# Attention with a two-expert feed-forward: another order of a unit's work on four engines, and the values' transfers cut by group

**Profiler page.** One profiled execution on the slowest core, in us unless ns is written; L12 is line 12 of the kernel. 1 busy time (PEld: TensorE's weight loads), 2 busy tenths in 40 slices (PEclk: granted clock), 3 DMA queues, 4 the chain that ended last, 5 costly groups with the idle time before them and its releaser, 6 DMA issues. The chain is left out here.

```text
span 561.2 us, 12836 instructions
## 1 busy us (share of the span) xinstructions
PE 472.5 (84%) x2919; PEld 355.4 (63%) x2920; DVE 427.5 (76%) x1319; ACT 352.7 (63%) x886; POOL 308.3 (55%) x296
## 2 busy tenths in 40 slices
PE   4588888888888888667979999999999999992892
PEld 2244434343333344337979999999999999992330
DVE  0589999999999999986667777777777777770595
ACT  1658888887888888834525555555555555552287
POOL 0000566666666666676766666666666665664021
PEclk9989999999999999976979999999999999997797
DMA  3844666666655554323422222222222222212895
GB/s 124 207 105 141 173 190 177 189 172 195 179 149 145 149 144 131 87 67 123 112 71 76 78 79 83 78 76 80 76 77 77 75 77 69 80 47 67 294 358 180
DMA packets 52909, 70.96 MB, mean 126 GB/s; under 512 B 8431, under 2 KB 31092, under 8 KB 52880
## 3 DMA queue, kind: packets, MB, share of 16 engines
q1 hardware_dynamic: 44240, 53.64, 33.6%
q0 software_dynamic: 8640, 17.00, 9.7%
HBM read 44.03 MB, written 27.49 MB: 127 GB/s over the span
## 5 line engine op out<-in xcount | busy, mean ns | idle before, releaser
L429 POOL DMA_INDIRECT expert_rows<-yres,slot x128 | 149.9, 1171 | 125.8 <-issue 95.1
L444 POOL DMA_INDIRECT expert_out<-yo,fdst x142 | 150.2, 1058 | 86.3 <-ACT yo L632 62.4
L832 PE MATMUL ps<-w2s,kv 128*128 x1136 | 140.9, 278 | 0.0
L832 PEld LDWEIGHTS ps<-w2s,kv 128*128 128x128 f32 x1136 | 135.4, 195 | 0.0
L817 PE MATMUL ps<-xb,state_r 128*128 128x256 f32 x852 | 119.3, 290 | 5.5 <-issue 3.3
L817 PEld LDWEIGHTS ps<-xb,state_r 128*128 128x128 f32 x852 | 107.0, 194 | 5.9 <-issue 5.9
L680 PE MATMUL ps<-xs,wx 128*128 128x512 f32 x160 | 82.6, 620 | 25.6 <-ACT vs L492 24.3
L632 ACT ACTIVATE yo<-ps,fw 128x128 f32<-128x128 f32 x142 | 44.5, 365 | 92.7 <-DVE fdst L1190 39.7
L620 ACT ACTIVATE kv<-ps 128x512 f32<-128x512 f32 x142 | 84.9, 598 | 22.3 <-PE ps L817 9.9
L913 DVE TENSOR_TENSOR_SCAN state<-dec,kv 128x512 f32<-128x512 f32 x64 | 75.9, 1209 | 0.0
L716 PE MATMUL ps<-state,others_c 128*128 128x512 f32 x128 | 67.0, 645 | 9.1 <-DVE state L923 8.8
(11 more groups left out here) (124 smaller groups left out, 581.8 us busy)
## 6 DMA issues: line engine op xcount, KB each, us to landing
kv<-values SPq DMA_DIRECT2D x64, 256.0 KB, 4.6
xl<-expert_rows SPq DMA_DIRECT2D x71, 131.0 KB, 2.1
xs<-x SPq DMA_DIRECT2D x16, 256.0 KB, 4.5
values<-vs SPq DMA_DIRECT2D x16, 256.0 KB, 2.0
state<-expert_out SPq DMA_DIRECT2D x16, 256.0 KB, 4.6
w1s<-expert_out SPq DMA_DIRECT2D x16, 256.0 KB, 5.0
out<-yres SPq DMA_DIRECT2D x16, 256.0 KB, 3.1
expert_out<-yo,fdst POOLq DMA_INDIRECT x142, 2.3
```

Of the source, the lines that this page charges most:

```text
L429: pool.indirect_dma_start(out=rows, out_offset=bass.IndirectOffsetOnAxis(ap=slot[:, s % 2, m:m + 1], axis=0), in_=yres[:, s * TL + t, :], ...
L444: pool.indirect_dma_start(out=ybuf, out_offset=bass.IndirectOffsetOnAxis(ap=fdst[:, s.of(RB), t:t + 1], axis=0), in_=yo[:, s.of(RB), t, :] ...
L832: mm = nc.tensor.matmul(ps[:, 5 + s.par, t * P:(t + 1) * P], hb[:, s.par, f, t * P:(t + 1) * P], w2s[:, bass.ds(e, 1), f, :].rearrange("p ...
```

**Timings so far.**

| | before |
|---|---|
| time, median of 3 | 563.58 us |
| profiled execution: its own time | 563.09 us |
| profiled execution: span | 561.2 us |
| busy: PE, VectorE, ScalarE, GpSimd | 472.5, 427.5, 352.7, 308.3 us |
| 98 to 126 us: PE, VectorE, ScalarE, GpSimd busy of 28 us | 22.69, 25.66, 22.62, 19.10 us |
| 266 to 520 us (experts): PE, VectorE, ScalarE, GpSimd busy of 254 us | 239.05, 174.85, 134.79, 159.01 us |

**Computes.**

```python
q, k, kg, v = heads(x @ Wq), heads(x @ Wk) * SCALE, heads(x @ Wg1 @ Wg2), heads(x @ Wv)
g = exp(log_sigmoid(kg) / 16)
state = state * g[..., None] + k[..., :, None] * v[..., None, :]   # along the 256 tokens
o = einsum('bhd,bhde->bhe', q, state)                               # in each step
o = (o - mean(o)) * rsqrt(var(o) + 1e-5)                            # per head
x = layernorm(x + (silu(x @ Wg + bg) * o) @ Wo)
w, sel = top_k(x @ gate_w.T, 2)                                     # softmax over the two
x = layernorm(x + sum of w * (silu(x @ w1[e]) @ w2[e]) for e in sel)
```

**Change tried.** The variances' matmul of unit s - 1 moves ahead of the queries and the keys of s + 1; on ScalarE `copy_v` moves ahead of `layer_apply`, `head_root` ahead of `copy_k`, and `row_fields` and `copy_q` to other places; on VectorE the fourth `keys_values` moves ahead of the scans, and the ranking and the places of s - 1 and s - 2 stand elsewhere. The four transfers that spread the values carry one group of all 128 rows each, where each carried all four groups of 32 rows; each group has a semaphore of its own.

```diff
-        v_out, v_in = sem("v_out"), [sem("v_in0"), sem("v_in1")]
+        v_out, v_in = sem("v_out"), [[sem(f"v_in{u}{g}") for g in range(G)] for u in range(2)]
...
-                wait(sp, v_in[s.par], s.half * (DK * 16))
+                wait(sp, kv_sb, (s.n - 1) * G)
                 sp.dma_start(values_at[s.par], vs[:]).then_inc(v_out, 16)
                 sp.wait_ge(v_out, (s.n + 1) * 16)
                 wait(sp, scan_sb, (s.n - 1) * G)
-                for k in range(DK):
-                    sp.dma_start(kv[k * 2 * H:(k + 1) * 2 * H, s.par], vrows[s.par]).then_inc(v_in[s.par], 16)
+                for g in range(G):
+                    sp.dma_start(kv[:, s.par, g, :], vrows[s.par, :, g].unsqueeze(0).to_broadcast([DK, 2 * H, UNIT])
+                                 ).then_inc(v_in[s.par][g], 16)
...
@@ ScalarE
                 decay_exp(s, k)
-                row_fields(s - 2, k2)
                 square(s - 1, k1)
+                copy_v(s + 1, kn)
                 layer_apply(s - 2, k2)
-                copy_v(s + 1, kn)
+                head_root(s - 1, k1)
                 copy_k(s + 1, kn)
-                head_root(s - 1, k1)
                 gates(s, k)
                 softplus_in(s + 1, kn)
+                row_fields(s - 2, k2)
                 squares(s - 1, k1, 2)
                 softplus_exp(s + 1, kn)
+                copy_q(s + 1, kn)
                 softplus_ln(s + 1, kn)
                 squares(s - 1, k1, 0)
-                copy_q(s + 1, kn)
                 layer_root(s - 1, k1)
...
@@ TensorE
                 values(s + 1, kn)
-                keys(s + 1, kn)
                 variances(s - 1, k1)
                 queries(s + 1, kn)
+                keys(s + 1, kn)
                 decays(s + 1, kn)
-                residual(s - 1, k1)
...
                 positions(s - 2, k2)
+                residual(s - 1, k1)
                 project_o(s - 1, k1)
+                heads(s, k, 0)
                 gate_inputs(s + 1, kn)
-                heads(s, k, 0)
                 heads(s, k, 1)
                 heads(s, k, 2)
                 heads(s, k, 3)
...
@@ VectorE
                     if g == 0:
                         dve.wait_ge(k_sb, s.n + 1)
-                        dve.wait_ge(v_in[s.par], (s.half + 1) * (DK * 16))
+                    dve.wait_ge(v_in[s.par][g], (s.half + 1) * 16)
...
-                one_hots(s - 2, k2)
                 log_sigmoid_d(s, k)
                 keys_values(s, k, 0)
+                keys_values(s, k, 1)
+                one_hots(s - 2, k2)
+                keys_values(s, k, 2)
                 row_diff(s - 2, k2)
-                keys_values(s, k, 1)
-                keys_values(s, k, 2)
+                keys_values(s, k, 3)
+                masks(s - 2, k2)
                 scan(s, k, 0)
-                masks(s - 2, k2)
                 scan(s, k, 1)
                 scan(s, k, 2)
                 head_gate(s - 1, k1)
-                keys_values(s, k, 3)
-                apply_gate(s - 1, k1)
-                product(s, k, 0)
-                scan(s, k, 3)
-                product(s, k, 1)
-                top_two(s - 1, k1, 0)
-                product(s, k, 2)
-                top_two(s - 1, k1, 2)
                 mask_sums(s - 2, k2)
                 slot_terms(s - 2, k2)
...
+                apply_gate(s - 1, k1)
+                product(s, k, 0)
+                product(s, k, 1)
+                scan(s, k, 3)
+                top_two(s - 1, k1, 0)
+                slots(s - 2, k2)
+                product(s, k, 2)
+                top_two(s - 1, k1, 2)
                 product(s, k, 3)
-                slots(s - 2, k2)
                 logit_diff(s - 1, k1)
```

**Effect.** Run time went up by 8.4%.

The changed kernel takes 610.47 us (median of four runs, 607.72 to 615.18), against 563.66 us before: ratio 1.0839, 95% interval 1.0765 to 1.0913. The profiled execution took 607.72 us, with a span of 605.9 us.

A forecast was written before the change was run, and what follows sets the result against it. VectorE was taken to set the pace in the steady units; 14 units times 0.89 us, 12.5 us, less about 0.5 us, brings 563.6 to 551.5 us, 8 times in 10 between 547 and 557.

The forecast's parts named there:

- VectorE's wait for head_root, 0.89 us a unit: At head_gate on VectorE: 8.0 us in nine units; moving variances ahead of queries and keys should make it vanish.
- The sum of the order, 12.1 us: Whole kernel: some 14 units times 0.89 us, 12.5 us, less about 0.5 us for residual waits.
- The transfers keep their bytes; ... I count nothing: Values' transfers: same bytes, so no cost counted; waiting by group may give back a part, also not counted.
- VectorE's wait for the transfers, 3.1 us: VectorE's wait for the values' transfers before the change: 3.1 us in the whole run, at the start.
- The rival named: slot_terms, ahead of apply_gate, waits for positions behind copy_k and head_root: 1.2 us in 15 units, about 581 us; slower 0.06.

**Why the prediction was wrong.**

The forecast was 551.5 us, faster by 2%; the kernel took 610.47 us, slower by 8.4%. The main cause is the form of the values' transfers. Each reads its 32 rows of DRAM four times over, and the four copies are its source's outermost dimension; so it runs on four of the 16 DMA engines, and a unit's four transfers share the same ones. With that form alone put into the kernel before, the time was 608.85 us; with the new order of the engines' work alone, 548.79 us.

**That VectorE's wait for head_root, 0.89 us a unit, would go: right.** VectorE's head_gate needs the result of head_root, the root of the head norm on ScalarE. In the changed kernel head_root ends some 4 us before head_gate. With the order alone a unit takes 13.20 us, against 14.25 us before; the forecast had read 13.29 us from the one unit that hadn't waited.

**The sum of the order, 12.1 us: right for the units, a little small for the kernel.** The forecast counted 14 units times 0.89 us, 12.5 us, less 0.5. From the first head_gate to the last the order alone takes 199.7 us against 212.2, 12.5 us less. The whole kernel gave 15.7 us between the medians (564.45 less 548.79) and 14.1 between the profiled executions (561.2 less 547.1); the 2 to 3 us beyond the units weren't traced.

**"The transfers keep their bytes; ... I count nothing": the step that failed.** The bytes are the same, 70.96 MB, as are the 128 rows of 2 KB of each transfer; the number of engines that carry them isn't. While the transfers run, the busy share of the 16 DMA engines is 0.26 at 100 GB/s, where it was 0.91 to 1.01 at 221 to 271 GB/s. A unit's megabyte then takes about 10.5 us, and VectorE's wait for it rose from 3.1 to 61.5 us over the run. With the order alone VectorE waits 4.4 us for transfers; the difference, 57.1 us, is nearly all of the 58.8 us between the two profiled executions (605.9 and 547.1 us), and between the median times it is 61.7 us. That it is the source's outermost dimension was shown with other rows of the same size: read as one run of 128 rows 543.04 us, as eight runs of 16 rows 549.75, as four of 32 rows 608.55, as two of 64 rows 762.24 us.

The Trainium skill says it outright, in "DMA: Bandwidth & Descriptors", section "Rules for kernel authors": a leading zero-stride broadcast of c copies, c below 16, confines the whole DMA to at most c engines. The traces agree: 0.26 of the engines with four copies. By the section "Why a DMA increments its semaphore by 16 and not by 1" of the same page of the Trainium skill, a DMA on k < 16 engines from SyncE's queue takes the lowest-numbered k; the share that stays at 0.26 with several transfers in flight agrees that they share one set, though no trace here shows their numbers.

**Where the slack went.** The forecast had read only VectorE's wait for the transfers, 3.1 us, not what else would queue behind them. The store of the values, which must land before they are read back, took 4.5 us in place of 2.0, and the loads of `x` 10.5 in place of 4.5. SyncE's own queue waited 69.1 us for that store to land, against 28.0 before and 29.7 with the order alone. So each unit's transfers also start later: at 186.86 us for a store issued at 181.91, 4.95 us, where the order alone needs 2.02.

**Why the order's gain doesn't show.** The two parts don't add up. The new transfers cost 44.4 us in the old order (608.85 less 564.45) and 61.7 us in the new one. With them the units take 251 us from the first head_gate to the last under either order, against 212.2 and 199.7 us with the old transfers. With the new transfers in the old order VectorE has no wait for head_root either: it is held up for 58.8 us by the transfers instead, so the wait that the order removes is worth nothing there.

**The rival named, VectorE held up at slot_terms by the positions, didn't occur.** No wait of that kind is among the changed kernel's waits. A slower outcome had been given a chance of 0.06 and was looked for in the order only; the transfers, the other half of the change, had no rival of their own.

**What stays open.** Of the 58.8 us between the two profiled executions, 1.7 are not accounted for by VectorE's wait. TensorE's clock fell as well: it waits for `go` for up to 3.4 us, and the granted clock is 0.50, the lower of the two levels (1.2 of 2.4 GHz), from 134 to 140 us, where it is idle for the first two. The output projection's matmuls take 420 ns each instead of 293 (means from 70 to 240 us). What that adds by itself wasn't tried.

**What to carry to other kernels.**

Before a transfer is rewritten with the same bytes and rows, look at the outermost dimension of its source: at 2, 4 and 8 it decided how many DMA engines worked on the transfer, and a broadcast put in front of the rows makes it the number of copies. The destination's was 32 or 128 rows throughout, so no run here shows what a small one there would do. In a profile the fewer engines show as a drop in the count of packets and as a DMA share that stays at a flat fraction while transfers are waiting; the price falls also on other transfers in flight, here the stores and the loads of `x`. Where one change holds two parts, price each by its own rival, and ask whether one makes the other worthless: here a gain of 15.7 us was gone once the transfers set the pace.

**What the runs showed of the hardware that wasn't expected.**

The packet count gives the engines of a transfer exactly: 12 fewer per transfer at an outermost dimension of 4, 8 fewer at 8, 14 fewer at 2, over 64 transfers each time. The rate follows the engines up to eight, 51, 100 and 181 GB/s with two, four and eight, and less beyond, 221 to 271 GB/s with sixteen. The time follows them less evenly. Sixteen and eight differ by 6.7 us (543.04 and 549.75): with eight VectorE waits only 4.3 us for the transfers in the whole run, and steady units take 13.2 us as with sixteen. Four add 58.8 us more, and two another 153.7.
